# Solve stage of a six-stage transformer kernel: values' product moved to its own slot, output products and query scores regrouped, gate by eight products

## Chip, cores and metric

The kernel runs on one core of one Trainium2 chip. The metric is the device time of one execution in microseconds.

## The reference, cut to what is computed

32 sequences of 32 tokens, 512 features, pass through six stages, each with a layernorm ahead and a residual sum behind. The change is in the second stage, `a0`. With 16 heads of 32 features it computes:

```python
q, k, v = h @ Wq, h @ Wk, h @ Wv;  beta = h @ Wb + bb;  q, k = rope(q, k)
p = softmax over strictly earlier tokens (k k^T * scale)
L = p * beta                                  # the gate, one number a token and head
u = solve_triangular(L + I, v, lower=True)    # a 32x32 system for each sequence and head
attn = softmax over tokens up to this one (q k^T * scale)
o = attn @ u;  x = x + o @ Wo
```

The other stages are cross attention (`x0`, `x1`), a quantised feed-forward layer (`f0`), attention with slopes (`a1`) and a layer with binarised weights (`f1`).

## The kernel before

The 1,024 tokens make eight tiles of 128 (four sequences each). Every stage goes over the eight tiles, and one pass is called a slot; slots are numbered through all stages, `g` = 0 to 47, so the `a0` stage is slots 8 to 15. Each engine has its instructions in an order written out by hand (`a0_slot` and `slot`, one for each engine), and semaphores join them. The matrix engine (PE) computes full-precision products of 512 columns as three products of high and low parts, four times over the contraction: twelve products for a projection. They come from generators, and `issue(products, n)` sends the next `n` of them, so a projection can be cut into pieces between other work. A slot's projections are for the next tile (queries, keys, values and the gate of `g + 1`) and for the tile before (the output projection of `g - 1`).

In an `a0` slot PE runs key scores (`score_kk`, bank `B_S`), then the five solve steps. The system is solved by repeated squaring: steps 0 to 3 multiply `L`'s power with itself and with the running `u`, the last one with `u` alone. Each step is 64 products of 32x32 blocks (in the trace two records a product), and after each step VectorE transposes the power (L866), adds to `u` (L867) and ScalarE copies the power back (`next_lk`, L523) in halves. A half of the next step waits for ScalarE's copy of that half. Query scores (`score_qk`) go to bank `B_V`. The values' product (`attend`, L1113) multiplies the transposed probabilities with `u` into bank `B_O`; VectorE's `o_norm` divides it by the sums, PE transposes the result (L1173), and the output projection uses it. The gate's product (`beta_project`) shares bank `B_O`, and VectorE adds the bias (`take_rest`, L758).

VectorE works through `make_l` (softmax of the key scores, L and its transposition L858), the sums and the normalisation of the tile before, the layernorm statistics of tile `g + 3` (L679, L680), and then the solve steps, with quarters of a later stage's weight preparation (L636, L628) between. GpSimd makes the layernorm's factors (L389 to L395) and ScalarE normalises with them (L453) ahead of its first copy for the solve.

`attends_late(g)` says for which slots the values' product is left to the next slot: in the kernel before, all slots of `a0`. That of slot 15 stands between the first pieces of stage `f0`.

Of the kernel before, what the change touches and what calls it, by code (L numbers as in the profile page):

```python
# [17 lines left out]
F32 = mybir.dt.float32  # L18
F32R = mybir.dt.float32r
FP8 = mybir.dt.float8e4  # L20
ALU = mybir.AluOpType
ACT = mybir.ActivationFunctionType
AX_X = mybir.AxisListType.X

P = 128
NB, S, H = 32, 32, 512
NH, HD = 16, 32
CTX_L, CTX_S = 128, 257
INNER = 1536
KT = H // P  # L30
TILES = NB * S // P
# [75 lines left out]
def build(nc, x, ctxT, consts, w, vec, out):  # L107

    with ExitStack() as es:
        def sb(name, shape, dt=F32):  # L110
            return es.enter_context(nc.sbuf_tensor(name, shape, dt))
# [19 lines left out]
        gu_scale = sb("gu_scale", [P, 2, MT])  # L131
        small_bc = sb("small_bc", [P, 2, NH])
        beta_raw = sb("beta_raw", [P, KT, NH])
        beta_w = sb("beta_w", [P, 2, KT, NH], F32R)
        stats = sb("stats", [P, 2, 6])
        mean_var = sb("mean_var", [P, 2, 2])
        norm = sb("norm", [P, 2, 3])
# [97 lines left out]
            return g - A0[0]  # L235

        def attends_late(g):

            return is_attn(g) and kind(g) == "a0"

# [173 lines left out]
        def _(act):  # L414
# [151 lines left out]
            for g in RUN1:  # L566
                a0_slot(g) if g in A0 else slot(g)
                if g == RUN1[0]:
                    for name in PREPARE_AT["first"]:
                        prepare(name)  # L570
                if g == BETA_AT:
                    act.wait_ge(beta_raw_loaded, 16)
                    nc.scalar.activation(beta_w[:, 0], beta_raw[:], ACT.Copy).then_inc(beta_hi, 1)

            act.wait_ge(f0_scales_ready, 1)
            for c in range(TILES // CHUNK):
# [33 lines left out]
        def _(dve):  # L610
# [139 lines left out]
            def take_rest(g):  # L750

                if not in_run(g):
                    return
                if kind(g) == "a0":
                    n = a0_index(g)
                    dve.wait_ge(bcast0_loaded, 32)
                    dve.wait_ge(beta_mm, n + 1)
                    nc.vector.tensor_tensor(beta[:, g % 2, :], ps[:, B_O, 0:NH], small_bc[:, 0, :],  # L758
                                            ALU.add).then_inc(beta_ready, 1)
                elif kind(g) == "a1":  # L760
                    a = attn_index(g)
                    dve.wait_ge(v_mm, a + 1)
                    dve.wait_ge(pv_mm, a - 1)
                    nc.vector.tensor_tensor(v_sb[:, g % 2, :], ps[:, B_V, :], solve[:, 2 * H:3 * H],
                                            ALU.add).then_inc(v_ready, 1)
# [104 lines left out]
            def a0_slot(g):  # L870
                if g == BESIDE_SOLVE_FROM:
                    clip_quarter(0, *BESIDE_SOLVE[0])
                make_l(g)
                if attends_late(g - 1):
                    sum_p()
                o_norm(g - 1)
                stats_next(g)
                solve_step(g, 0)
                rotate_q(g + 1)
                split_o(g - 1)  # L880
                solve_step(g, 1)
                take_rest(g + 1)
                quarter_beside_solve(g, 0)
                solve_step(g, 2)
                rotate_k(g + 1)
                quarter_beside_solve(g, 1)
                solve_step(g, 3)
                causal_shift(g)
                solve_step(g, 4)
                transpose_p(g)  # L890
                take_a(g + 2)
                quarter_beside_solve(g, 2)

            def slot(g):
                if attends_late(g - 1):
                    residual(g - 2)
                    sum_p()
                o_norm(g - 1)
                if is_attn(g):
                    alibi_shift(g) if kind(g) == "a1" else causal_shift(g)  # L900
                stats_next(g)
                if is_attn(g):
                    transpose_p(g)
                split_o(g - 1)
                if is_attn(g):
                    sum_p()
                for name in PREPARE_AT.get(g, ()):
                    prepare(name)
                rotate_q(g + 1)
                take_q(g + 1)  # L910
                if g + 1 in A0:
                    take_rest(g + 1)
                rotate_k(g + 1)
                take_k(g + 1)
                if g + 1 not in A0:
                    take_rest(g + 1)
                take_a(g + 2)
                if g != 2 * TILES:
                    residual(g - 1)
                take_sign(g)  # L920

            for g in RUN1:
                a0_slot(g) if g in A0 else slot(g)
                if g == RUN1[0]:
                    for name in PREPARE_AT["first"]:
                        prepare(name)
                    dve.wait_ge(consts_loaded, 16)
                if g == BETA_AT:
                    dve.wait_ge(beta_hi, 1)
                    nc.vector.tensor_tensor(beta_w[:, 1], beta_raw[:], beta_w[:, 0].bitcast(F32),  # L930
                                            ALU.subtract).then_inc(beta_w_ready, 1)

                    dve.wait_ge(f0_vec_loaded, 48)
                    step(nc.vector.tensor_scalar(scale_bc[:], scale_bc[:], 1.0 / FP8_MAX, None, ALU.mult))
                    nc.vector.tensor_scalar(gu_scale[:], gu_scale[:], 1.0 / FP8_MAX, None,
                                            ALU.mult).then_inc(f0_scales_ready, 1)
# [54 lines left out]
        def _(pe):  # L991
# [4 lines left out]
            def mm3(dst, hi, lo, w_hi_of, w_lo_of, nk, done):  # L996

                for k in range(nk):
                    nc.tensor.matmul(dst, hi(k), w_hi_of(k), start=(k == 0), stop=False)  # L999
                    yield  # L1000
                    nc.tensor.matmul(dst, hi(k), w_lo_of(k), start=False, stop=False)  # L1001
                    yield
                    last = nc.tensor.matmul(dst, lo(k), w_hi_of(k), start=False, stop=(k == nk - 1))  # L1003
                    if k == nk - 1:
                        last.then_inc(done, 1)
                    yield

            def issue(products, n=None):

                for i, _ in enumerate(products):  # L1010
                    if i + 1 == n:
                        break
# [70 lines left out]
            def beta_project(g):  # L1083
                if is_attn(g) and kind(g) == "a0":
                    a = attn_index(g)
                    pe.wait_ge(beta_w_ready, 1)
                    pe.wait_ge(o_ready, a - 1)
                    yield from mm3(ps[:, B_O, 0:NH], lambda k: a_hi[:, g % 2, k, :], lambda k: a_lo[:, g % 2, k, :],
                                   lambda k: beta_w[:, 0, k, :], lambda k: beta_w[:, 1, k, :], KT, beta_mm)

            def sign_project(g):
                if not (in_run(g) and kind(g) == "f1"):
# [36 lines left out]
            def head_scores(bank, lhs, quads):  # L1129

                for m in quads:
                    for b in range(BPT):
                        tok = slice(P * m + S * b, P * m + S * (b + 1))
                        last = nc.tensor.matmul(ps[S * b:S * (b + 1), bank, P * m:P * (m + 1)], lhs[:, tok],  # L1134
                                                kT_bd[:, :, tok], start=True, stop=True)
                return last
# [17 lines left out]
                    pe.wait_ge(shifted, a)  # L1154
                head_scores(B_S, kT, range(KT)).then_inc(kk_mm, 1)

            def score_qk(g, half):

                pe.wait_ge(v_ready, attn_index(g) + 1)
                last = head_scores(B_V, qT, range(KT // 2 * half, KT // 2 * (half + 1)))  # L1160
                if half:
                    last.then_inc(score_mm, 1)

            def o_transpose(g):
                if not is_attn(g):
# [67 lines left out]
            def a0_slot(g):  # L1233
                k, v, y = k_project(g + 1), v_project(g + 1), out_project(g - 1)
                score_kk(g)
                issue(q_project(g + 1))
                if attends_late(g - 1):
                    attend(g - 1)
                issue(k, 8)
                solve_step(g, 0)  # L1240
                o_transpose(g - 1)
                issue(k)
                solve_step(g, 1)
                issue(y, 2)
                issue(beta_project(g + 1))
                issue(y, 1)
                solve_step(g, 2)
                issue(y, 2)
                score_qk(g, 0)
                issue(y, 1)  # L1250
                solve_step(g, 3)
                issue(y, 1)
                score_qk(g, 1)
                if transposed_here(g):
                    ln_transpose(g + 2)
                qk_transpose(g + 1)
                issue(y)
                last_solve_step(g)
                issue(v)

            def slot(g):
                if is_attn(g):
# [135 lines left out]
```

## Time and profile before

| what | value |
|---|---|
| time, median of 3 runs | 793.96 us (785.76 to 795.78) |
| the profiled execution's own time | 786.82 us |
| its span, first to last instruction | 784.9 us |
| PE busy | 705.9 us (90%) |
| VectorE (DVE) busy | 550.9 us (70%) |
| ScalarE (ACT) busy | 279.4 us (36%) |
| GpSimd (POOL) busy | 101.6 us (13%) |
| mean granted PE clock | 0.967 of full speed |

The profiled execution is one run; 1.9 us of its time lie outside its span. Busy shares are means over all stages. A product's record is longer than its step in a run, since products are pipelined, so steps are read from start to start. PEld is the weight load, DVE VectorE, ACT ScalarE, POOL GpSimd. A granted clock of 1.00 is 2.4 GHz and 0.50 is 1.2 GHz.

### The profile page before, as it was taken

The page shows a single profiled execution, that of the slowest core. Times are in us where ns is not written, and L with a number is a line of the kernel's source. Part 1 is how long each engine was busy: PE and PEld are TensorE (multiplying, and loading weights), DVE is VectorE, ACT ScalarE, POOL GpSimd, SP SyncE. Part 2 cuts the span into 40 slices and gives each one's busy share as a digit, 9 for nine tenths or more (in the row PEclk, how much of TensorE's full clock was granted, in tenths as well). Part 3 has the DMA queues.
Part 4 walks back from the last instruction along what each step waited for, and adds up shares of the span by engine and source line. Part 5 has one row for each costly group of instructions (what it writes and reads, how often), then busy time and mean ns, then how long its engine had stood idle before and what let it go on. Part 6 is the DMA issues. An engine that isn't in the chain of part 4 may idle for free.

```text
span 784.9 us, 33893 instructions
## 1 busy us (share of the span) xinstructions
PE 705.9 (90%) x15560; PEld 583.4 (74%) x15560; DVE 550.9 (70%) x1036; ACT 279.4 (36%) x499; POOL 101.6 (13%) x191
## 2 busy tenths in 40 slices
PE   1899998989999999878979999988999999999665
PEld 1688786667777777767969898967786888888544
DVE  3799855787878888775845454459995786776545
ACT  3444314533534434433834251444441121111121
POOL 3111121120110110200001010011110010001222
PEclk9999998999999999989989999999999999999788
DMA  8232100010101001101120030033200000000011
GB/s 289 98 103 85 51 7 2 7 58 4 58 4 57 4 8 53 58 3 58 55 81 1 1 121 1 1 112 102 79 7 3 4 3 3 3 2 3 2 39 68
DMA packets 16604, 33.29 MB, mean 42 GB/s; under 512 B 2000, under 2 KB 2128, under 8 KB 16464
## 3 DMA queue, kind: packets, MB, share of 16 engines
q1 hardware_dynamic: 15952, 30.10, 11.4%
q8 instruction: 122, 2.00, 1.1%
q0 software_dynamic: 512, 1.05, 0.7%
q14 instruction: 18, 0.15, 0.1%
HBM read 29.05 MB, written 2.10 MB: 40 GB/s over the span
## 4 chain that ended last, share of the span: by engine, by line
PE 78%; DVE 9%; issue 7%; ACT 3%; DMA 2%; POOL 1%; SPq 0%; DVEq 0%; ACTq 0%; POOLq 0%
PE ps L1113 16%; PE ps L999 13%; PE ps L1003 12%; PE ps L1001 11%; PE ps L1300 10%; PE ps L1332 6%; PE ps L1032 3%; PE ps L1134 2%; PE ps L1103 2%; PE ps L1173 1%; DMA raw<-x_wq 1%; DVE stats L679 1%; PE ps L1144 1%; DMA raw<-x_wo 1%; DVE row_max L699 1%
## 5 line engine op out<-in xcount | busy, mean ns | idle before, releaser
L999 PE MATMUL ps<-wt,a_hi 128*128 128x512 f32 x256 | 108.3, 423 | 9.1 <-DVE a_lo L684 9.0
L1001 PE MATMUL ps<-wt,a_hi 128*128 128x512 f32 x256 | 103.1, 403 | 1.2 <-issue 1.2
L1003 PE MATMUL ps<-wt,a_lo 128*128 128x512 f32 x256 | 103.6, 405 | 0.3 <-issue 0.3
L1113 PEld LDWEIGHTS ps<-solve 32*32 32x32 f32 x5120 | 70.9, 106 | 26.4 <-issue 18.9
L1113 PE MATMUL ps<-solve 32*32 32x64 f32 (+1 forms) x5120 | 78.5, 213 | 12.2 <-DVE solve L858 4.4
L389 POOL TENSOR_SCALAR norm<-mean_var 128x1 f32<-128x1 f32 x48 | 12.6, 263 | 593.9 <-DVE mean_var L680 593.6
L1300 PE MATMUL ps<-a_hi,wt 128*128 128x256 f32 x320 | 75.8, 281 | 1.8 <-issue 1.8
L1300 PE MATMUL ps<-a_lo,wt 128*128 128x256 f32 x320 | 75.5, 278 | 0.0
L472 ACT ACTIVATE ex<-sc 128x512 f32<-128x512 f32 x32 | 20.2, 632 | 154.3 <-DVE sc L700 154.3
L999 PEld LDWEIGHTS ps<-wt,a_hi 128*128 128x128 f32 x256 | 49.5, 194 | 22.4 <-issue 11.7
L453 ACT ACTIVATE xn<-xres,norm 128x512 f32<-128x512 f32 x48 | 39.1, 816 | 70.7 <-POOL norm L395 70.7
L1300 PEld LDWEIGHTS ps<-a_hi,wt 128*128 128x128 f32 x320 | 60.4, 189 | 2.1 <-issue 1.8
L1300 PEld LDWEIGHTS ps<-a_lo,wt 128*128 128x128 f32 x320 | 59.9, 187 | 0.2
L999 PE MATMUL ps<-wt,o_hi 128*128 128x512 f32 x128 | 57.4, 448 | 2.1 <-issue 2.1
L1003 PEld LDWEIGHTS ps<-wt,a_lo 128*128 128x128 f32 x256 | 49.3, 192 | 13.3 <-issue 1.9
L1001 PEld LDWEIGHTS ps<-wt,a_hi 128*128 128x128 f32 x256 | 49.3, 193 | 9.6
L1332 PE MATMUL ps<-wt 128*128 128x512 f32 x192 | 47.2, 407 | 7.8 <-issue 7.8
L1001 PE MATMUL ps<-wt,o_hi 128*128 128x512 f32 x128 | 53.4, 417 | 0.6 <-issue 0.6
L1003 PE MATMUL ps<-wt,o_lo 128*128 128x512 f32 x128 | 53.8, 421 | 0.0
L459 ACT ACTIVATE a_hi<-ps 128x512 fp32r<-128x512 f32 x48 | 28.0, 589 | 61.9 <-PE ps L1032 36.6
L1332 PEld LDWEIGHTS ps<-wt 128*128 128x128 f32 x192 | 37.6, 198 | 16.6 <-issue 8.6
L684 DVE TENSOR_TENSOR a_lo<-ps,a_hi 128x512 fp32r<-128x512 f32 x48 | 32.3, 678 | 22.0 <-ACT a_hi L459 21.8
(124 smaller groups left out, 1419.7 us busy)
## 6 DMA issues: line engine op xcount, KB each, us to landing
raw<-gate_w SPq DMA_DIRECT2D x3, 1024.0 KB, 5.3
raw<-up_w SPq DMA_DIRECT2D x3, 1024.0 KB, 6.0
raw<-down_w SPq DMA_DIRECT2D x3, 1024.0 KB, 5.7
raw<-a_wqkv SPq DMA_DIRECT2D x3, 1024.0 KB, 5.4
raw<-x_wq SPq DMA_DIRECT2D x2, 1024.0 KB, 6.7
raw<-x_wo SPq DMA_DIRECT2D x2, 1024.0 KB, 5.5
raw<-a_wo SPq DMA_DIRECT2D x2, 1024.0 KB, 5.2
out<-xres SPq DMA_DIRECT2D x8, 256.0 KB, 2.0
```

What stands on the lines that cost most here:

```text
L453: nc.scalar.activation(xn[:, g % 2, :], xres[:, g % TILES, :], ACT.Identity, scale=norm[:, g % 2, 1:2], bias=norm[:, g % 2, 2:3]).then_inc ...
L459: nc.scalar.activation(a_hi[:, g % 2, :, :], ps[:, ln_bank(g), :].rearrange("p (k t) -> p k t", k=KT), ACT.Copy).then_inc(a_hi_ready, 1)
L472: nc.scalar.activation(ex[:, 0, :], sc[:, 0, :], ACT.Exp).then_inc(exp_done, 1)
L684: nc.vector.tensor_tensor(a_lo[:, g % 2, :, :], ps[:, ln_bank(g), :].rearrange("p (k t) -> p k t", k=KT), a_hi[:, g % 2, :, :].bitcast(F32 ...
L999: nc.tensor.matmul(dst, hi(k), w_hi_of(k), start=(k == 0), stop=False)
L1001: nc.tensor.matmul(dst, hi(k), w_lo_of(k), start=False, stop=False)
L1003: last = nc.tensor.matmul(dst, lo(k), w_hi_of(k), start=False, stop=(k == nk - 1))
L1032: last = nc.tensor.transpose(ps[:, ln_bank(g), P * k:P * (k + 1)], xn[:, g % 2, P * k:P * (k + 1)], ident)
L1103: last = nc.tensor.matmul(ps[:, B_Q + g % 2, :], part[:, g % 2, k, :], weight(UNITS[UNIT["sign"]][2][0], k), start=(k == 0 and j == 0), st ...
L1113: last = nc.tensor.matmul(dst(h, rows), lhs(h, rows), rhs(h, rows), start=True, stop=True)
L1300: last = nc.tensor.matmul(ps[:, bank, CHUNK * P * half:CHUNK * P * (half + 1)], slot_mem(UNITS[unit][2][0])[:, col0:col0 + P], part[:, :, ...
L1332: last = nc.tensor.matmul(ps[:, B_S + i, :], fuse[:, j, m, P * i:P * (i + 1)], weight(UNITS[unit][2][0], m % 4), start=(m == 0 and j == 0) ...
```

## The change

- `attend(g)` stands at the end of its own slot, behind the value projection, in slots 8 to 14. `attends_late` holds for slot 15 alone. The softmax sums on VectorE (`sum_p`) stay where they were; the condition for them has the name `sums_late` now.
- The output products of the tile before come in runs of 3, 4 and 5 instead of 2, 1, 2, 1, 1 and 5.
- `score_qk` is issued in one piece behind solve step 3, instead of in halves on both sides of it.
- The gate takes two products instead of three for each of the four parts of the contraction: the high part of the input with high and low weights side by side (32 columns), and the low part with the high weights (16 columns). The two halves of the sum then stand in different columns and VectorE adds them, so it has two additions for a gate. `beta_w` is laid out anew for this.

```diff
-        beta_w = sb("beta_w", [P, 2, KT, NH], F32R)
+        beta_w = sb("beta_w", [P, KT, 2, NH], F32R)
...
         def attends_late(g):
 
+            return g == 2 * TILES - 1
+
+        def sums_late(g):
+
             return is_attn(g) and kind(g) == "a0"
...
-                    nc.vector.tensor_tensor(beta[:, g % 2, :], ps[:, B_O, 0:NH], small_bc[:, 0, :],
+                    step(nc.vector.tensor_tensor(beta[:, g % 2, :], ps[:, B_O, 0:NH], small_bc[:, 0, :], ALU.add))
+                    nc.vector.tensor_tensor(beta[:, g % 2, :], ps[:, B_O, NH:2 * NH], beta[:, g % 2, :],
                                             ALU.add).then_inc(beta_ready, 1)
...
-                    yield from mm3(ps[:, B_O, 0:NH], lambda k: a_hi[:, g % 2, k, :], lambda k: a_lo[:, g % 2, k, :],
-                                   lambda k: beta_w[:, 0, k, :], lambda k: beta_w[:, 1, k, :], KT, beta_mm)
+                    for k in range(KT):
+                        nc.tensor.matmul(ps[:, B_O, 0:2 * NH], a_hi[:, g % 2, k, :],
+                                         beta_w[:, k, :, :].rearrange("p a n -> p (a n)"), start=(k == 0), stop=False)
+                        yield
+                        last = nc.tensor.matmul(ps[:, B_O, 0:NH], a_lo[:, g % 2, k, :], beta_w[:, k, 0, :],
+                                                start=False, stop=(k == KT - 1))
+                        if k == KT - 1:
+                            last.then_inc(beta_mm, 1)
+                        yield
...
                 score_kk(g)
                 issue(q_project(g + 1))
-                if attends_late(g - 1):
-                    attend(g - 1)
                 issue(k, 8)
                 solve_step(g, 0)
                 o_transpose(g - 1)
                 issue(k)
                 solve_step(g, 1)
-                issue(y, 2)
+                issue(y, 3)
                 issue(beta_project(g + 1))
-                issue(y, 1)
                 solve_step(g, 2)
-                issue(y, 2)
-                score_qk(g, 0)
-                issue(y, 1)
+                issue(y, 4)
                 solve_step(g, 3)
-                issue(y, 1)
-                score_qk(g, 1)
+                score_qk(g)
                 if transposed_here(g):
                     ln_transpose(g + 2)
                 qk_transpose(g + 1)
                 issue(y)
                 last_solve_step(g)
                 issue(v)
+                if not attends_late(g):
+                    attend(g)
```

## Rows read from the trace of the kernel before

**Rows 1.** The page, part 4: the longest chain by engine.
```profile
PE 78%; DVE 9%; issue 7%; ACT 3%; DMA 2%; POOL 1%; SPq 0%; DVEq 0%; ACTq 0%; POOLq 0%
```
**Rows 2.** Slot 10: stretch, length, busy time of each engine (records), clock, DMA share, GB/s.
```profile
186.00:215.80 29.80, 28.81 (x910) 22.88 (x909) 24.59 (x52) 13.12 (x25) 3.96 (x5) 1.00 0.13 40
```
**Rows 3.** Chain of waits through slot 10: start, length, what.
```profile
186.06 1.05 PE ps L1134 x32
...
194.25 0.69 DVE stats L679
...
197.24 0.37 ACT solve L523
...
205.09 0.57 PE ps L1134 x16
...
211.17 0.23 PE ps L1001
...
211.63 1.24 PE ps L1113 x83
...
215.87 0.23 PE ps L1134
```
**Rows 4.** Timeline of PE in slot 10: start, length, what, idle before it.
```profile
190.00 1.29 PE L1113 MATMUL ps<-solve,pT 32*32 32x32 f32 x128
191.22 0.50 PE L999 MATMUL ps<-wt,a_hi 128*128 128x512 f32 x1
...
197.66 1.98 PE L1113 MATMUL ps<-solve 32*32 32x64 f32 x127 [0.58 <-ACT solve L523]
...
200.77 0.17 PE L999 MATMUL ps<-beta_w,a_hi 128*128 128x16 f32 x1
...
202.02 0.48 PE L1003 MATMUL ps<-wt,o_lo 128*128 128x512 f32 x1
202.43 1.99 PE L1113 MATMUL ps<-solve 32*32 32x64 f32 x128
204.35 0.50 PE L999 MATMUL ps<-wt,o_hi 128*128 128x512 f32 x1
...
206.01 1.99 PE L1113 MATMUL ps<-solve 32*32 32x64 f32 x128
207.93 0.49 PE L999 MATMUL ps<-wt,o_hi 128*128 128x512 f32 x1
...
208.93 0.66 PE L1032 MATMUL ps<-cst,xn 128*128 128x128 f32 x4
```
**Rows 5.** Timeline of PE in slot 15: solve step 0.
```profile
343.48 1.82 PE L1113 MATMUL ps<-solve 32*32 32x64 f32 x60 [4.38 <-DVE solve L858]
```
**Rows 6.** PE's waits in the stage (total, times, longest); stretches between two of them.
```profile
PE ps L1113 <- issue: 5.2, 8, 1.4
...
PE ps L999 <- issue: 1.5, 1, 1.5
...
141.13:144.58 3.45, 1.99 (x128) 1.83 (x128) 3.38 (x7) 1.26 (x2) 2.43 (x2) 1.00 0.07 15
251.76:256.06 4.30, 4.00 (x127) 3.17 (x127) 3.68 (x9) 0.64 (x1) 0.99 (x3) 1.00 0.02 6
```
**Rows 7.** Stretches of slots 9 and 15 with a lower clock, as in rows 2.
```profile
178.00:181.50 3.50, 3.50 (x15) 3.07 (x13) 1.69 (x3) 2.90 (x6) 0.00 (x0) 0.54 0.00 0
341.70:348.50 6.80, 4.68 (x132) 4.14 (x132) 5.54 (x14) 1.08 (x3) 1.05 (x3) 0.50 0.01 2
```
**Rows 8.** Timeline of VectorE in slots 10 and 14, ScalarE and PE at slot 14's end.
```profile
202.27 0.17 DVE L758 TENSOR_TENSOR beta<-ps,small_bc 128x16 f32<-128x16 f32 x1 [1.21 <-PE ps L1003]
...
332.44 2.37 ACT L516 ACTIVATE kT_bd<-ps 32x512 f32<-32x512 f32 x4
...
334.28 0.71 DVE L836 STREAM_TRANSPOSE pT<-ex 128x512 f32<-128x512 f32 x1
...
336.80 1.08 PE L1134 MATMUL ps<-kT_bd,kT 128*32 128x128 f32 x32
```

More of the change, by code:

```diff
@@ L572, in _ @@
                     act.wait_ge(beta_raw_loaded, 16)
-                    nc.scalar.activation(beta_w[:, 0], beta_raw[:], ACT.Copy).then_inc(beta_hi, 1)
+                    nc.scalar.activation(beta_w[:, :, 0, :], beta_raw[:], ACT.Copy).then_inc(beta_hi, 1)
             act.wait_ge(f0_scales_ready, 1)
@@ L873, in a0_slot @@
                 make_l(g)
-                if attends_late(g - 1):
+                if sums_late(g - 1):
                     sum_p()
@@ L894, in slot @@
             def slot(g):
-                if attends_late(g - 1):
+                if sums_late(g - 1):
                     residual(g - 2)
@@ L929, in _ @@
                     dve.wait_ge(beta_hi, 1)
-                    nc.vector.tensor_tensor(beta_w[:, 1], beta_raw[:], beta_w[:, 0].bitcast(F32),
+                    nc.vector.tensor_tensor(beta_w[:, :, 1, :], beta_raw[:], beta_w[:, :, 0, :].bitcast(F32),
                                             ALU.subtract).then_inc(beta_w_ready, 1)
@@ L1155, in score_kk, with score_qk @@
                 head_scores(B_S, kT, range(KT)).then_inc(kk_mm, 1)
-            def score_qk(g, half):
+            def score_qk(g):
                 pe.wait_ge(v_ready, attn_index(g) + 1)
-                last = head_scores(B_V, qT, range(KT // 2 * half, KT // 2 * (half + 1)))
-                if half:
-                    last.then_inc(score_mm, 1)
+                head_scores(B_V, qT, range(KT)).then_inc(score_mm, 1)
             def o_transpose(g):
@@ L1236, in a0_slot @@
                 issue(q_project(g + 1))
-                if attends_late(g - 1):
-                    attend(g - 1)
                 issue(k, 8)
```

## Prediction

> **What bounds the kernel now.** I first read the page's share of the longest chain by engine: PE, the matrix engine, holds 78% of it [rows 1]. An average like that covers six stages with different limits, so the next view was busy time by stretch, with one slot (one token tile of the solve stage) per stretch. Slot 10 lasts 29.8 us and PE is busy for 28.8 of them [rows 2]. What counts for this change is where in the slot PE is the bound. The chain of waits through slot 10 shows it. It leaves PE as soon as the key scores are done (186.06 plus 1.05 us), runs through VectorE's softmax, L matrix and layernorm statistics, GpSimd's norm and ScalarE's copy [rows 3], and comes back to PE with solve step 1 at 197.66 [rows 4] (steps are counted from 0, as in the code). So a slot has two halves:
>
> - The **head**, 11.6 us from the key scores to solve step 1. VectorE, GpSimd and ScalarE set its length. What PE does there (query projection, values' product of the tile before, key projection, solve step 0) is covered, and PE even waits 0.58 us at the end [rows 4].
> - The **tail**, 18.2 us from solve step 1 to the next key scores at 215.87 [rows 3]. There PE runs one piece after the other and waits for no engine, only now and then for "issue". In the tail each microsecond of PE counts.
>
> **The change part by part.**
>
> *Values' product.* Its small products take 1.22 us (190.00 to 191.22) [rows 4]. In slots 9 to 15 the product of the tile before stands in the head, where it costs nothing: taking it out only lengthens PE's wait before solve step 1 from 0.58 to about 1.8 us. The change puts it at the end of its own slot's tail, in slots 8 to 14. Its inputs are there by then: in slot 14 VectorE's transposed probabilities are done at 334.28 + 0.71 and ScalarE's key copies, which the key scores after it need, at 332.44 + 2.37, while the tail ends at 336.80 [rows 8]. So the product waits for nothing and is exposed: 7 x 1.22 = **+8.5 us**. Does the head get shorter in return? The copy of the values into the solve's buffer may now run earlier, but solve step 0 needs the transposed L too, and the chain of [rows 3] does not pass through the values' product. In slot 15 the product comes out from ahead of a wait of 4.38 us for that transposed L [rows 5], which simply starts earlier. So nothing is given back.
>
> *Gate by eight products.* Twelve products with 16 columns took 1.25 us (200.77 to 202.02) [rows 4], 0.104 us each. Four of the eight have 32 columns, a width that the trace does not have; a product of 512 columns in a run takes 0.23 us [rows 3], so 16 more columns cost between nothing and 0.01 us, and I take 0.104 for all eight. That is -0.42 us, eight times (slot 7 issues the first gate): **-3.3 us**. VectorE gets one more add of 0.17 us [rows 8], ahead of a quarter of the weight preparation and of the work that solve step 3 needs. But the gate's products end 0.4 us earlier, so it is covered; with that cover gone it costs 8 x 0.2 = 1.6 us.
>
> *Out products in runs.* A lone output product between the gate and solve step 2 took 0.41 us (202.02 to 202.43) [rows 4] against 0.23 inside a run: a change of product shape costs about 0.1 us on either side. The first group becomes three products and the gate, one change less: -0.1. "Two products, half of the query scores, one product" took 1.66 us, from the end of step 2 at 204.35 to step 3 at 206.01 [rows 4]; without the scores' 0.57 [rows 3] and the lone 0.41 the two are 0.68, and four in a row 0.68 + 2 x 0.23 = 1.14: -0.52. "One product, other half" took 1.00 (207.93 to 208.93) [rows 4]; all query scores in one piece are as many products as the key scores, 1.05 [rows 3]: +0.05. Together nearly -0.6 in each of slots 8 to 14. In slot 15, where the solve steps wait for ScalarE more often, I take half. **-4.3 us**. ScalarE's copies for step 3 still come in time by my count; the bound on the other side is that PE waits for them and the whole term is lost.
>
> Sum so far: 8.5 - 3.3 - 4.3 = +0.9 us.
>
> *Instruction supply.* PE's waits for "issue" belong to no product. The two largest groups are 6.7 us in the stage [rows 6]. They come at regular places: between two neighbouring ones lie 128 products and 128 weight loads (127 and 127 where a wait instruction or two took the place), a block of 256 instructions, and from the end of one such wait to the end of the next took 3.45 and 4.30 us [rows 6], while a solve step alone uses up 256 instructions in about 1.9. The change makes the tail denser. From step 1's start to the last step's end (211.63 + 1.24) some 1,150 instructions took 15.2 us [rows 3, 4], 3.4 us a block; after the change about as many take 14.2, 3.15 us a block. And values' product and key scores, 160 products and as many loads in 2.2 us, now stand together, where a wait delays the whole head. Bounds: if all these waits vanish, -6.7; if each of four borders in a tail comes 0.2 us short and each seam waits as long as the longest of before (1.4 us [rows 6]), 7 x (4 x 0.2 + 1.4) = +15. The first needs every wait to go and the second every border to be hit. As the number of instructions hardly changes I stay near no change and take a seventh of the upper end: **+2 us**.
>
> The Trainium skill, "Runtime: NRT & Kernel Launch", section "Instruction fetch mechanics", says that instructions are refilled in blocks of 256 and that the cost of crossing into the next block is mostly hidden. By that this last term would be 0 and the sum +0.9 us. The trace agrees on the 256; it disagrees on the hiding, by the 6.7 us above.
>
> Sum: +2.9 us on the profiled execution, 786.8 to 789.7. The profiled run lies below the median of the three timed runs, 793.96, and the runs spread over 10 us. Carried over to the median it is 796.9; as the faster of the runs are as likely to be met as the slower, I say **796 us**. A measurement of this kernel can hardly tell 2% (16 us) from no change.
>
> **The rivals.**
>
> *The supply waits go (faster).* If the new order suits the supply, the 6.7 us go, and slot 9's stretch at a mean clock of 0.54, nearly the lower level of 1.2 GHz [rows 7], which cost half of its 3.5 us, goes as well: 0.9 - 6.7 - 1.7 = -7.5, so 786 us. For it: 1.5 us of the waits stood before an output product [rows 6], and these come to stand in runs, with fewer instructions to the microsecond. Against it: as many instructions run in less time.
>
> *Waits in the head lower the clock (slower).* Slot 15's wait of 4.38 us [rows 5] was followed by a stretch at 0.50, the level of 1.2 GHz [rows 7]. The change makes PE idle for 1.8 us before every solve step 1, and for up to 0.4 before step 0. If that is enough, each slot gets 3.5 us or somewhat more at the lower level, as slot 9 did, and loses 1.7 to 2.5: 7 x 2.5 = 17.5, with the +0.9 812 us, with some supply waits 814. It decides from an idle time between 1.5 us, which left the clock at 1.00 in 141.13 to 144.58 [rows 6], and 4.38. Against it: 1.8 is near the lower of the two.
>
> *The product waits at its new place.* If a late softmax holds back the transposed probabilities, the value projection no longer covers them. The margin in slot 14 is 336.80 - 334.99 = 1.8 us [rows 8]. VectorE's order sets when they are done and PE's tail gets 1 us shorter, which leaves 0.8. If it falls to -0.6, 7 x 0.6 = +4: 801 us.
>
> *The grouping does nothing*, since PE then waits for ScalarE's copies instead: the 4.3 us stay unsaved, 801 us as well.
>
> **How the numbers follow.** Forecast 0.60; faster rival 0.17; the two at 801 together 0.15; clock rival 0.08. The range takes in the faster rival and, above 801, half of the supply term's upper bound: **785 to 808**. No case reaches 778, faster by over 2%: 0.03. Over 810, slower by over 2%, is the clock rival: 0.07. Within 2%: 0.90.
>
> **What would show it.** In the profile after, the values' product stands between the value projection and the key scores, 1.2 us long. PE's wait for ScalarE's copy before solve step 1 is about 1.8 us in each slot. From key scores to that step it is still 11.6 us. The gate takes 0.83 us, the four output products 1.1. A steady slot stays within 0.5 us of 29.8. Wrong would be a head shorter than 11.3 us, waits for "issue" under 3 or over 15 us in the stage, or a granted clock of 1.2 GHz in more than two slots.

## The result and the profile after

The changed kernel took 809.25 us (median of 4 runs, 805.53 to 814.17) against 793.47 for the kernel before in the same comparison: ratio 1.022, 95% interval 1.0127 to 1.0313. A second comparison gave 1.0324 (1.0255 to 1.0394). It is slower, by 2 to 3%, and outside the range that was given. Ratios leave out runs more than 1.5% above the fastest of their kernel and medians hold all of them, which matters most for the kernel with five wide products below, where three of ten runs are left: its ratio is 0.9989, its median 1.0% above that of the kernel before.

The profiled execution took 811.58 us, its span is 809.8 us against 784.9. By stretches, with the columns of [rows 2] (length, busy time of each engine, clock, DMA share): the solve stage first, then all behind it, for the kernel after and then the kernel before.

```profile
122.82:381.88 259.06, 220.40 (x7052) 180.10 (x7052) 192.21 (x412) 101.24 (x193) 29.58 (x39) 0.96 0.08 24
381.88:809.70 427.82, 387.12 (x6080) 326.91 (x6080) 272.08 (x489) 131.34 (x238) 48.49 (x101) 0.96 0.10 34
```
```profile
120.80:363.11 242.31, 224.20 (x7080) 179.30 (x7081) 191.58 (x405) 102.04 (x193) 29.55 (x39) 0.97 0.08 26
363.11:784.90 421.79, 384.83 (x6080) 325.21 (x6080) 272.19 (x489) 131.31 (x238) 48.49 (x101) 0.96 0.11 35
```

The stage lost 16.8 us, what lies behind it 6.0 and what lies ahead 2.0. PE's busy time in the stage fell by 3.8 us, while the stage got longer by 16.8. So the loss is waiting, 20.6 us more of it.

First the parts that went as planned. The timeline of PE in slot 11 after the change answers to [rows 4]: gate, solve step 2, four output products, step 3, all query scores, transposes, values' product, key scores.

```profile
234.81 0.18 PE L1094 MATMUL ps<-beta_w,a_hi 128*128 128x32 f32 x1
...
235.69 1.80 PE L1125 MATMUL ps<-solve 32*32 32x64 f32 x113
...
238.06 0.50 PE L1004 MATMUL ps<-wt,o_hi 128*128 128x512 f32 x1
...
239.19 1.75 PE L1125 MATMUL ps<-solve 32*32 32x64 f32 x109
...
241.61 1.08 PE L1146 MATMUL ps<-kT_bd,qT 128*32 128x128 f32 x32
242.62 0.66 PE L1037 MATMUL ps<-cst,xn 128*128 128x128 f32 x4
...
249.48 1.29 PE L1125 MATMUL ps<-solve,pT 32*32 32x32 f32 x128
250.70 0.54 PE L1146 MATMUL ps<-kT_bd,kT 128*32 128x128 f32 x12
```

The gate takes 0.88 us instead of 1.25, the four products 1.13, the scores 1.01, the values' product 1.22. The chain of waits through the same slot answers to [rows 3]: key scores at 219.88, VectorE, GpSimd, ScalarE's copy, solve step 1 at 231.47. The head is 11.6 us as before; it is so in slots 9 to 12, while slots 13 to 15 have 13.5, 14.3 and 12.4 us.

```profile
219.88 1.05 PE ps L1146 x32
...
228.07 0.69 DVE stats L683
...
231.05 0.37 ACT solve L527
231.42 0.04 issue
231.47 1.98 PE ps L1125 x125
```

In slot 9 PE waits 1.60 us for that copy, where the kernel before waited 0.58 in slot 10 [rows 4]. Slot 10 has the same 1.6 us now; in slots 11 to 15 waits for issue take up most of that room or all of it.

```profile
165.60 1.99 PE L1125 MATMUL ps<-solve 32*32 32x64 f32 x128 [1.60 <-ACT solve L527]
```

Now what did not. The list of PE's waits in the stage after the change (total, times, longest) answers to [rows 6]:

```profile
PE ps L1125 <- issue: 16.8, 18, 3.2
...
PE ps L1146 <- issue: 6.1, 5, 2.0
...
PE ps L1004 <- issue: 1.5, 2, 0.8
```

These are 24.4 us of waits for issue (24.3 before the groups are rounded). Before, all groups together were 8.2, with 6.7 in the two largest [rows 6]. Their places say what they are. If PE's records (weight loads, products and semaphore waits) are numbered from 0 at the start, the number of every product in the stage that waited for issue leaves 193, 194 or 195 when divided by 256, in the two kernels and in all the runs below: each wait stands at a border between blocks of 256 instructions. The worst slot is 13, with 37.25 us where slot 11 has 30.90 (stretches):

```profile
219.80:250.70 30.90, 28.48 (x912) 23.06 (x905) 24.67 (x53) 13.02 (x26) 3.96 (x5) 1.00 0.04 7
282.15:319.40 37.25, 29.87 (x914) 24.30 (x907) 24.86 (x53) 13.20 (x26) 3.96 (x5) 0.95 0.10 32
```

Its head begins like this in PE's timeline (key scores' last product, solve step 0 up to its 105th record, the rest of step 0):

```profile
284.60 0.30 PE L1146 MATMUL ps<-kT_bd,kT 128*32 128x128 f32 x1 [1.37 <-issue]
...
290.36 1.66 PE L1125 MATMUL ps<-solve 32*32 32x64 f32 x105 [0.61 <-DVE solve L863]
293.69 0.53 PE L1125 MATMUL ps<-solve 32*32 32x64 f32 x23 [1.66 <-issue]
```

The first wait cuts into the key scores, on which VectorE's whole chain hangs; the second into solve step 0. Behind the stage there is one large wait of the same kind, in the scores of stage `x1`. The kernel before waited in these scores too, 64 instructions earlier in them, but only 0.78 us (second line). Ahead of them it waited 1.28 us for VectorE, where it is 0.40 now:

```profile
559.34 0.47 PE L1125 MATMUL ps<-kT,qT 32*32 32x32 f32 x17 [4.44 <-issue]
```
```profile
537.04 0.62 PE L1113 MATMUL ps<-kT,qT 32*32 32x32 f32 x49 [0.78 <-issue]
```

### The profile page after: what moved, and what is told of

It reads as the page before. It is cut to its first block, busy times and chain, and to the rows that moved or that the text cites. A ratio compares the mean times of both kernels' runs of the same rounds, so it can differ in the third digit from the quotient of the medians.

```text
span 809.8 us, 33837 instructions
## 1 busy us (share of the span) xinstructions
PE 706.1 (87%) x15528; PEld 587.2 (73%) x15528; DVE 551.5 (68%) x1044; ACT 278.6 (34%) x499; POOL 101.6 (13%) x191
## 4 chain that ended last, share of the span: by engine, by line
PE 77%; DVE 9%; issue 9%; ACT 3%; DMA 2%; POOL 1%; SPq 0%; DVEq 0%; ACTq 0%; POOLq 0%
PE ps L1125 17%; PE ps L1004 12%; PE ps L1008 11%; PE ps L1006 11%; PE ps L1306 10%; PE ps L1338 6%; PE ps L1037 3%; PE ps L1146 2%; PE ps L1183 2%; PE ps L1115 2%; DMA raw<-x_wq 1%; PE ps L1156 1%; DMA raw<-x_wo 1%; DVE stats L683 1%; DVE row_max L703 1%
## 5 line engine op out<-in xcount | busy, mean ns | idle before, releaser
L1004 PE MATMUL ps<-wt,a_hi 128*128 128x512 f32 x256 | 109.7, 429 | 10.3 <-DVE a_lo L688 8.7
L1125 PE MATMUL ps<-solve 32*32 32x64 f32 (+1 forms) x5120 | 83.8, 217 | 29.3 <-issue 16.8
L1125 PEld LDWEIGHTS ps<-solve 32*32 32x32 f32 x5120 | 74.4, 109 | 45.6 <-issue 36.9
L1006 PE MATMUL ps<-wt,a_hi 128*128 128x512 f32 x256 | 104.8, 409 | 0.6 <-issue 0.6
L393 POOL TENSOR_SCALAR norm<-mean_var 128x1 f32<-128x1 f32 x48 | 12.6, 263 | 618.9 <-DVE mean_var L684 618.5
L1004 PEld LDWEIGHTS ps<-wt,a_hi 128*128 128x128 f32 x256 | 50.2, 196 | 23.7 <-issue 12.6
L1006 PEld LDWEIGHTS ps<-wt,a_hi 128*128 128x128 f32 x256 | 50.4, 197 | 10.0 <-issue 0.2
L701 DVE SCALAR_TENSOR_TENSOR sc<-ps,cst 128x512 f32<-128x512 f32 x32 | 22.0, 686 | 36.9 <-PE ps L1146 28.0
```

The lines of the kernel that those rows point to most:

```text
L701: step(nc.vector.scalar_tensor_tensor(out=heads(sc[:, buf, :]), in0=heads(ps[:, bank, :]), scalar=SCALE, in1=in1, op0=ALU.mult, op1=ALU.add))
L1125: last = nc.tensor.matmul(dst(h, rows), lhs(h, rows), rhs(h, rows), start=True, stop=True)
```

## The experiments

The theory to test: PE waits for its next block of 256 instructions, and the change puts small products so that the blocks' borders hurt more (supply). Rivals: the values' product's own 8.5 us are the loss and the waits are chance (exposure); the regrouping costs the time (grouping).

| kernel | median us | before, same comparison | ratio (95%) | solve stage us | waits for issue in it |
|---|---|---|---|---|---|
| before | 793.47 | | | 242.3 | 8.2 |
| after | 809.25 | 793.47 | 1.022 (1.0127 to 1.0313) | 259.1 | 24.3 |
| after again | 811.34 | 786.25 | 1.0324 (1.0255 to 1.0394) | 261.0 | 22.8 |
| product moved, nothing else | 804.15 | 786.24 | 1.0199 (1.0103 to 1.0294) | 254.9 | 13.0 |
| after, product back in the head | 792.89 | 786.24 | 1.0083 (1.0047 to 1.0119) | 240.4 | 10.5 |
| after, 128 instructions at the start | 801.41 | 786.24 | 1.0189 (1.0114 to 1.0264) | 254.9 | 16.6 |
| before, 128 instructions at the start | 784.88 | 786.24 | 1.0005 (0.996 to 1.005) | 240.4 | 8.7 |
| after, 128 instructions in slot 11 | 798.99 | 786.25 | 1.016 (1.0103 to 1.0217) | 254.4 | 13.6 |
| after, five wide products | 794.07 | 786.25 | 0.9989 (0.9914 to 1.0065) | 245.4 | 9.6 |
| product back, filler at the gate | 783.74 | 786.25 | 0.9979 (0.9939 to 1.002) | 238.8 | 8.3 |
| product back, filler in the head | 786.97 | 785.21 | 1.0042 (1.0001 to 1.0083) | 236.9 | 10.1 |
| same, 128 at the start | 784.77 | 785.21 | 0.9989 (0.995 to 1.0028) | 239.4 | 12.9 |
| same, 64 at the start | 780.38 | 785.21 | 0.9937 (0.9905 to 0.9969) | 236.1 | 7.3 |
| after, 64 instructions in slot 13 | 796.46 | 781.56 | 1.0191 (1.0074 to 1.0307) | 250.2 | 16.0 |

The last two columns are read from each kernel's one profile, so they carry the spread of single runs (259.1 and 261.0 for the same kernel): from the first key scores of slot 8 to the first product of stage `f0`, and the sum of PE's waits put down to issue in that stretch.

**The values' product moved, nothing else.**

```diff
-                if attends_late(g - 1):
-                    attend(g - 1)
                 issue(k, 8)
...
                 issue(v)
+                if not attends_late(g):
+                    attend(g)
```

> The kernel before with one part of the change alone: the values' product at the end of its own slot. Supply theory (the lost time is PE waiting for its next block of 256 instructions): the product is exposed by 7 x 1.2 us and the waits for issue in the solve stage rise from 8 to between 15 and 25 us, so 803 to 815 us. Exposure theory (the product's own time is the whole loss, and the waits are chance): +8.5 us and waits of about 8, so 800 to 804. Grouping theory (the runs of output products and the scores in one piece cost the time): within 4 us of 802, and the next kernel is the slow one.

Measured 1.0199, with the stage 12.6 us longer and 4.8 us more waits. The times expected start from about 793.5 for the kernel before, which took 786.24 here, so the gain or loss has to be compared and not the time: 1.0199 is +15.7 us, its interval +8 to +23, against +8.5 by the exposure theory and +10 to +22 by the supply theory. The interval holds both. The exposure is there, 8.5 + 4.8 = 13.3 for 12.6, but the waits rose less than the supply theory asked (13 instead of 15 to 25), and 4.36 of them are one wait in slot 12's key scores, whose instruction packet started at 254.63, as a weight transfer ended. The profile is that of a run of 809.93 us, 5.8 above the median. The grouping theory would need the next kernel to be the slow one.

**The product back in the head, the rest of the change kept.**

```diff
                 issue(q_project(g + 1))
+                if attends_late(g - 1):
+                    attend(g - 1)
                 issue(k, 8)
```

> The changed kernel with the values' product put back into the head of the next slot; grouping and the gate of eight products stay. Supply theory: the tail is denser by about 1 us a slot, part of which comes back as waits for blocks, so waits of 8 to 16 us in the stage and 785 to 793 us. Exposure theory: the 7.6 us saved by grouping and gate are kept in full, 784 to 788. Grouping theory: 800 or more.

1.0083: most of the loss is gone, so moving the product is the larger part. But not all: grouping and gate should have made it faster than before. The median, 792.89, lies in the 785 to 793 of the supply theory only because this comparison is a faster one: those times meant up to 8.5 us less than the kernel before, and it took 6.5 us more. That expectation failed, and the exposure theory's 784 to 788 with it; the grouping theory's 800 or more, 6.5 us over the kernel before, is just reached. In the stage the kernel gained 1.9 us with 2.3 us more waits. Behind the stage it took 426.1 us against 421.8, with a wait for issue of 4.31 us in the scores of `x1`, as the changed kernel has. Ahead of it, 129.1 against 120.8 is not the change's: the code up to slot 7's gate is the same, and this profile is of a run of 797.42 us, 4.5 above the median. So this kernel alone does not clear the grouping. The three with filler in the head below do, and the one with filler at the gate: they have the same grouping and gate, take 236.1 to 239.4 us for the stage against 242.3, and are level with the kernel before or faster in all but one (1.0042).

**128 instructions at the start of the changed kernel, and of the kernel before.**

```diff
             pe.wait_ge(consts_loaded, 16)
+            for _ in range(32):
+                nc.tensor.matmul(ps[0:S, B_Y, 0:1], cst[0:S, 0:S], cst[0:S, 0:1], start=True, stop=True)
```

> The changed kernel with 32 products of one column at the start, before any work: 128 more instructions, which move every border between blocks of 256 by half a block and cost under 1 us themselves. Supply theory: the waits for issue move to other instructions, still 128 + 128 records apart, their sum in the stage changes from 24 us by 4 us or more, and slots 12 to 14, whose key scores held a border, get faster; the time lies off 809 by the same amount, most likely at 798 to 806. Exposure theory and grouping theory: 807 to 812.

> The kernel before with the same 128 instructions at the start. Supply theory: the waits move likewise; their sum in the stage, 8 us, may go either way by up to 6 us, since the values' product in the head has cover behind it, so 788 to 800. Exposure theory and grouping theory: no change, 791 to 796.

128 more instructions, and the profiled span of the changed kernel is 796.3 us instead of 809.8 and 810.3. Slots 13 and 14 have their head of 11.7 us again, and the pair of waits of slot 13 stands in slots 9 and 10 now (PE's timeline of slot 10, key scores and solve step 0):

```profile
187.19 0.86 PE L1146 MATMUL ps<-kT_bd,kT 128*32 128x128 f32 x23 [1.31 <-issue]
...
193.55 1.42 PE L1125 MATMUL ps<-solve 32*32 32x64 f32 x84 [0.64 <-DVE solve L863]
196.79 1.49 PE L1125 MATMUL ps<-solve 32*32 32x64 f32 x44 [1.82 <-issue]
```

Work that stands in PE's first idle stretch (3.56 us there) moved the waits and the sum of the waits (24.3 to 16.6). The timed runs do not confirm a gain: the ratio is 1.0189, inside the interval of the unpadded kernel's first comparison and below that of the second. The kernel before did not care (1.0005).

**128 instructions in slot 11 alone.**

```diff
                 issue(k, 8)
+                if g == 11:
+                    for _ in range(32):
+                        nc.tensor.matmul(ps[0:S, B_KK, 0:1], cst[0:S, 0:S], cst[0:S, 0:1], start=True, stop=True)
                 solve_step(g, 0)
```

> The changed kernel with 32 products of one column in slot 11 alone, ahead of solve step 0, where PE waits anyway: 128 more instructions, so that from slot 12 on no border between blocks falls on the key scores or the query projection. Theory of the seam (a border just ahead of solve step 0's wait holds the request for the next block back, so that the waiting time is lost for it): the heads of slots 13 to 15 go from 13.5, 14.3 and 12.4 to about 11.7 us, the waits in the stage from 24 to about 17, and the time lies 5 to 8 us under the changed kernel of this call. Plain density theory (waits come anywhere in the tail, wherever the borders lie): the same sum of waits within 3 us and the same time.

811.34 to 798.99 in one comparison, more than the 5 to 8 us expected: 6.6 us of it in the stage against the repeat's profile and 6.2 behind it (427.6 to 421.4), where the borders moved as well. The waits are 13.6 us, under the 17 expected. Slot 13's head has its plain shape, with the wait for ScalarE's copy back at its end:

```profile
284.37 1.08 PE L1146 MATMUL ps<-kT_bd,kT 128*32 128x128 f32 x32
290.94 1.99 PE L1125 MATMUL ps<-solve 32*32 32x64 f32 x128 [0.63 <-DVE solve L863]
...
296.02 1.99 PE L1125 MATMUL ps<-solve 32*32 32x64 f32 x128 [1.59 <-ACT solve L527]
```

**Five wide products in the place of the values' product.** The values' product of slots 8 to 14 is left out here.

```diff
+                if kind(g) == "a0" and not attends_late(g):
+                    for k in range(5):
+                        last = nc.tensor.matmul(ps[:, B_O, :], o_hi[:, k % KT, :], weight(11, k % KT),
+                                                start=(k == 0), stop=(k == 4))
+                    last.then_inc(pv_mm, 1)
+                else:
+                    blocks(col(ps[:, B_O, :]), col(pT), rhs).then_inc(pv_mm, 1)
```

> The changed kernel with the values' product of slots 8 to 14 left out (the output of that stage is not the reference's) and five products of 512 columns in its place: about the same 1.2 us of PE's time with 10 instructions where there were 256. Supply theory: waits for issue in the stage under 10 us, and 10 to 16 us faster than the changed kernel of this call. Exposure theory: PE's time at that place is what counts, so the same as the changed kernel within 3 us.

This is the test that separates the theories best. PE spends as much time at that place (1.26 us in slot 11, against 1.22), with 246 fewer instructions. The median falls from 811.34 to 794.07, by 17.3 us, the ratio from 1.0324 to 0.9989, and the stage by 13.7 to 15.6 us. The waits for issue in the stage (PE's list of waits):

```profile
PE ps L1125 <- issue: 6.3, 11, 1.5
...
PE ps L1146 <- issue: 2.7, 2, 1.7
PE ps L1156 <- issue: 0.6, 1, 0.6
```

Exposure as the whole loss falls: what the product costs is more its instructions (some 14 to 16 us in the stage) than its time (8.5). With fewer instructions the borders lie elsewhere too; but none of the three places for them that were tried with the product in the tail brought the stage under 250 us (254.9, 254.4, 250.2), and here it is 245.4.

**The changed kernel again.**

> The changed kernel once more, as the one to compare with in this call. Supply theory: the waits for issue come at the same instructions as in its first profile, at the key scores and solve step 0 of slots 13 and 14 again, 18 to 28 us in the stage; ratio to the kernel before 1.015 to 1.03. If the waits are chance, they come elsewhere.

The waits come at the same records: the last product of slot 13's key scores and the 106th record of solve step 0 (PE's timeline, to be laid beside the one of slot 13 above).

```profile
283.75 0.30 PE L1146 MATMUL ps<-kT_bd,kT 128*32 128x128 f32 x1 [1.37 <-issue]
...
289.52 1.66 PE L1125 MATMUL ps<-solve 32*32 32x64 f32 x105 [0.61 <-DVE solve L863]
293.12 0.53 PE L1125 MATMUL ps<-solve 32*32 32x64 f32 x23 [1.94 <-issue]
```

**Product back in the head, with filler for the instructions that the gate saves**, first ahead of the gate, then ahead of solve step 0 with three places for the borders.

```diff
                     pe.wait_ge(o_ready, a - 1)
+                    for _ in range(2):
+                        nc.tensor.matmul(ps[0:S, B_O, 64:65], cst[0:S, 0:S], cst[0:S, 0:1], start=True, stop=True)
```

> The changed kernel with the values' product back in the head of the next slot (grouping and gate of eight stay), and two products of one column ahead of each gate, which restore the number of instructions: from slot 8 to the end the borders lie as in the kernel before, but for the new order inside a slot. Supply theory: the 0.8% that the same kernel without them lost was the borders' move, in the later stages above all, so now 0.2 to 1% faster than the kernel before. Rival: grouping or gate cost time themselves, so again 0.5 to 1.2% slower.

```diff
                 issue(k, 8)
+                for _ in range(2):
+                    nc.tensor.matmul(ps[0:S, B_KK, 0:1], cst[0:S, 0:S], cst[0:S, 0:1], start=True, stop=True)
                 solve_step(g, 0)
```

> The order with the values' product in the head, grouping and gate of eight; the eight instructions that each gate saves are put back as two products of one column, this time ahead of solve step 0 where PE waits anyway, and two stand at the start for slot 7's gate. Borders as in the kernel before. Supply theory: the saving of 0.8 to 1.0 us a slot shows, 0.4 to 1.1% faster than before. Rival (grouping and gate save nothing): within 0.3% of before.

> The same with 128 more instructions at the start, so that the borders lie as in the kernel before with 128, which was level with before. Supply theory: the sum of waits differs from the kernel above by a few us either way, time 0 to 1.5% under before. Rival: within 0.3% of before, as the kernel above.

> The same with 64 more instead of 128. Supply theory: a third place for the borders, and a third sum of waits; the three kernels of this call have the same products and differ by 3 us or more between the best and the worst. Rival: all three the same within their intervals.

The first lies at the lower edge of what was expected, and its interval reaches over 1 (0.9979, to 1.002): inconclusive. With the filler in the head the stage is 5.4 us shorter than before, as grouping and gate promise, yet the time is 0.4% longer: behind the stage it took 425.3 us against 421.8. The borders there were not those of before after all: the filler stands in eight slots and at the start, 72 instructions for the 64 that the gates save, so from slot 15 on they lie eight off. That expectation failed. The second is level with before and tells nothing apart. The third, with 64 instructions at the start, is 0.6% faster than the kernel before and so the fastest of all: 236.1 us for the stage and 418.5 behind it. The three have the same products, fillers apart, and lie 6.6 us apart. The third's waits for issue in the stage:

```profile
PE ps L1146 <- issue: 4.1, 3, 1.8
PE ps L1125 <- issue: 3.2, 6, 0.8
```

That the place of a border is not all of its price is seen in the first of these kernels. It has its border in the scores of `x1` at the same instruction as the kernel before, and waits 4.16 us there where that one waited 0.78:

```profile
538.60 0.63 PE L1127 MATMUL ps<-kT,qT 32*32 32x32 f32 x29 [4.16 <-issue]
```

In the kernel before the packet had started at 534.60, ahead of a weight transfer; here it started at 536.28, behind most of one that had begun at 533.20. The DMA view of 534.5 to 535.0 before, then of 533.2 to 536.2 here:

```profile
q8 instruction: 1, 0.02, 14.2%
```
```profile
q1 hardware_dynamic: 416, 0.85, 90.7%
```

**64 instructions in slot 13 alone.** What remained open was why a border in the key scores costs a second wait in solve step 0, although PE stands idle between the two. The diff is that of slot 11 above with `g == 13` and 16 products.

> The changed kernel with 16 products of one column (64 instructions) in slot 13 alone, between the key projection's first part and solve step 0's wait. In slot 13 the border lies in the key scores, about 45 instructions ahead of that wait. Theory that the wait holds the request for the next block back: with 64 instructions more ahead of it the request goes out before the wait, an instruction packet moves during slot 13's query and key projection, and the wait of 1.7 to 1.9 us inside solve step 0 of slot 13 goes; the wait at the key scores ahead of it (1.4 us) stays, and so do slots 8 to 12. Rival (a plain shortage of packets at that place): the wait in solve step 0 stays within 0.5 us, only some 64 instructions earlier.

The second wait is gone, the first stays to the hundredth (PE's timeline):

```profile
287.27 0.30 PE L1146 MATMUL ps<-kT_bd,kT 128*32 128x128 f32 x1 [1.37 <-issue]
...
293.38 1.95 PE L1125 MATMUL ps<-solve 32*32 32x64 f32 x125
```

The DMA view says how. In the changed kernel, from the border in slot 13's key scores to behind solve step 0's begin (284.6 to 291.3), nothing moved at all:

```profile
DMA packets 0, 0.00 MB, mean 0 GB/s; under 512 B 0, under 2 KB 0, under 8 KB 0
```

With the 64 instructions, in 287.27 to 293.3, one instruction packet did:

```profile
q8 instruction: 1, 0.02, 1.4%
```

In the changed kernel, with solve step 0's semaphore wait some 45 instructions behind the border, the next packet started at 291.38, 1.0 us after that wait had ended. With the wait 64 instructions further on it started at 288.57, 1.3 us behind the border and well ahead of the wait. So a semaphore wait close behind the border held the request for the next block back. How close it has to be is not shown: only these two distances, 45 and 109, were tried. That was expected and is what came; the stage took 250.2 us instead of 259.1 and 261.0, which is not that one wait alone, as the 64 instructions move the borders of slots 14 and 15 too, whose heads are 11.7 us again. Two timed runs do not make the time's own gain sure (1.0191, up to 1.0307).

## Why the prediction was wrong

**The step that failed is the instruction supply term.** It was put at +2 us, "a seventh of the upper end". It measured +16.1 in the stage (8.2 to 24.3), a little over the upper bound of +15. The reason given for the small size was that "the number of instructions hardly changes". That holds for a slot (1,828 to 1,820 records of PE in the trace) and not for its tail, from solve step 1 to the next key scores: the product brings 256 instructions there, 1,190 become 1,440. In slot 10 before, 256 of them passed in 3.90 us; in slot 11 after, in 3.42, about the 3.45 that lay between two supply waits [rows 6]. The prediction's own count of the tail, 1,150 instructions in 15.2 us, ends at the last solve step, ahead of the product. What the runs showed in its place is the exchange of the product for five wide ones: with 10 instructions instead of 256 the waits are 9.6 us.

Of the 24.3 us, 14.0 stand in the tails (5.9 before) and 10.3 in the heads (2.4 before). The seam, where values' product and key scores follow each other, was seen and its price bounded (1.4 us a slot), but one wait of it was counted where there are two: a border cuts the key scores, which start the chain that sets the head, and then solve step 0's wait holds the next request back. That made the heads of slots 13 to 15 longer than the plain 11.7 us by 1.9, 2.6 and 0.7. Other waits in the heads fell into time that PE would have waited for ScalarE, and the heads of slots 8, 11 and 12 got shorter, so all eight heads together grew by 2.8 us and the tails by 13.9. Where the borders fall could have been counted from the instructions of a slot: about 1,820 are 28 more than seven blocks, so they drift by 28 a slot, 168 over the six steps from slot 9 to slot 15, and over so many steps they are likely to meet a given piece somewhere.

The other terms came as they were forecast: values' product 7 x 1.22 = +8.5; the gate with its group of output products 2.23 to 1.68 (200.20 to 202.43 before, 234.01 to 235.69 after), the second group 1.66 to 1.13, the scores 1.00 to 1.01, together -1.07 in seven slots, -7.5. 8.5 - 7.5 + 16.1 = 17.1, and the stage lost 16.8. That the sum meets so nearly is in part luck. Some of the waits in the heads cost nothing, and the tails lost 4.8 us more than 8.5 - 7.5 and their own 8.1 us of waits; three of them ran at a mean clock of 0.92 to 0.94, one before. For the kernel with 128 instructions in slot 11 the same sum gives 8.5 - 7.5 + 5.4 = 6.4, and its stage lost 12.1.

Behind the stage, where the prediction had no term, the wait in `x1` added 2.8 us (4.44 + 0.40 instead of 0.78 + 1.28) of the 6.0 lost there.

**The gate's eight products** were costed by their time alone. Eight instructions less in eight slots also move every later border; slot 7's product already waited 2.0 us for issue in the first profile, where the kernel before did not wait, though not in the repeat. This was missing. The wait in `x1` is not shown to come from it, as it stands at the same border in the kernel with filler at the gate.

**Right**: what sets the head, and its length in slots 9 to 12; that the product is exposed in its new place, at 1.22 us; the price of the gate (0.83 said, 0.88 measured) and of four products in a row (1.14 said, 1.13). Of the signs, three missed: the wait for ScalarE ahead of solve step 1 is not about 1.8 us in each slot but 1.6 in slots 9 and 10 (with 0.6 ahead of step 0) and 0.2 or none from slot 11 to 15; the heads of slots 13 to 15 are longer than 11.6; and slot 11, the least disturbed, took 30.9 us, 1.1 over 29.8. The sign of being wrong, over 15 us of waits for issue, came.

**The rivals.** The clock did not fall for the idle head: slot 9, with 0.64 and 1.60 us of waits, kept 1.00 (2.4 GHz):

```profile
154.00:186.00 32.00, 27.58 (x904) 22.63 (x904) 24.63 (x53) 12.93 (x25) 3.97 (x5) 1.00 0.12 36
```

It fell behind supply waits instead, in slot 13 for one, to a mean of 0.95 (its stretch above); 5% of 37 us is under 2 us. The four microseconds behind that slot's longest wait stood near the level of 1.2 GHz (the clock is the third number from the end):

```profile
308.00:312.00 4.00, 4.00 (x85) 3.36 (x86) 1.89 (x4) 0.15 (x1) 0.00 (x0) 0.57 0.01 4
```

Seen alone, this makes the test "1.2 GHz in more than two slots" come true, but not by the rival's cause. The product did not wait at its new place for its inputs, and the grouping saved what it promised. The slower side came by another way, the supply.

The Trainium skill, "Runtime: NRT & Kernel Launch", section "Instruction fetch mechanics", says that the cost of crossing into the next block is mostly hidden. The measurement decides: 8 us in the stage were not hidden before, 24 after, and exchanging 256 instructions for 10 that take as long together brought the waits to 9.6 and took most of the loss away.

The Trainium skill, "TensorEngine Tiling (Array Packing)", section "Key Properties", says that a change of tiling mode drains the engine. The traces fit that with a small price: a lone output product between gate and solve step took 0.41 us against 0.23 in a run [rows 3, 4], and the order with fewer changes is part of the 7.5 us saved above.

## What to carry to other kernels

Count a small product by its instructions as well as its time: where 256 instructions would pass in under some 3.4 us here, the supply is the bound (no two of PE's instruction packets in the stage started less than 3.2 us apart in any of these profiles). A piece that was free beside other engines can then cost more by its instructions than by its time in a dense place (14 to 16 us in the stage beside the products' own 8.5). Where waits put down to issue recur at multiples of 256 instructions, lay the borders out by count, keep them off the work that starts another engine's chain and off the instructions just ahead of a long wait (45 ahead was too near here), and try a few fillers in idle stretches before judging an order. An edit that changes the number of instructions moves every border behind it, so compare stage by stage and not by the total alone.

## What was not expected of the hardware

- 16 products without use, 64 instructions in one slot of eight, shortened the profiled stage by 9 to 11 us (259.1 and 261.0 to 250.2), eight to ten times the 1.1 us that they take. They moved the borders of the slots behind as well.
- An instruction packet can also be late behind a weight transfer. In slot 13's tail the changed kernel waited 3.2 us, the longest of all its waits in the stage, and did so again in the repeat. Between the block's border and that wait's end (301.45 to 307.9) the queues held:

```profile
q1 hardware_dynamic: 528, 1.05, 50.3%
q8 instruction: 1, 0.02, 0.9%
```

  The packet started at 305.58, near the end of a transfer that had begun at 302.01. It was the same with every wait of over 3 us in the stage (slot 13 here and in the repeat, slot 12 in the first experiment), and the two kernels with the same border in `x1` waited 0.78 and 4.16 us as the packet came ahead of such a transfer or behind it. No run took a transfer away, so this is a strong coincidence and not shown as a cause.
- Two profiles of the same kernel have their waits for issue at the same records, to 0.01 us in one of them (1.37 and 1.37), while their single runs spread by 1%.
